# A fused block (recurrent attention, top-2 of 8 experts) on one core: old-key matmuls in eight pieces, another order on GpSimd, gathers by group of 128 rows, expert tiles from block 2

**Profiler page.** The page is one execution under the profiler, slowest core; times in us unless marked ns, Lnnn a source line. Parts: engine busy times, 40 slices in busy tenths (PEclk is TensorE's granted clock), DMA queues, the critical chain, the costliest instruction groups (busy, mean ns, idle before and its releaser), DMA issues.

```text
span 1081.2 us, 26710 instructions
## 1 busy us (share of the span) xinstructions
PE 702.2 (65%) x8094; PEld 646.8 (60%) x8094; DVE 643.1 (59%) x3274; ACT 442.0 (41%) x1529; POOL 411.4 (38%) x575
## 2 busy tenths in 40 slices
PE   2236112360796868585896969788768786769980
PEld 2125111260795857575786858678758775769970
DVE  5493434887648586878477786848758367231112
ACT  0341211322353535353481826347254462537650
POOL 7590233424120303054514506362460562637044
PEclk8558555675797868686897979789688885869985
DMA  9930000012250414042352615355253461447652
GB/s 170 146 110 4 3 18 19 21 22 79 67 136 26 125 39 123 27 112 91 100 154 70 191 44 160 87 141 163 71 150 96 117 174 28 142 143 198 183 161 65
DMA packets 116381, 107.39 MB, mean 99 GB/s; under 512 B 15985, under 2 KB 88625, under 8 KB 116242
## 3 DMA queue, kind: packets, MB, share of 16 engines
q1 hardware_dynamic: 104242, 84.30, 31.0%
q0 software_dynamic: 9920, 20.34, 6.3%
q10 hardware_dynamic: 2080, 1.05, 0.3%
HBM read 75.22 MB, written 27.26 MB: 95 GB/s over the span
## 4 chain that ended last, share of the span: by engine, by line
PE 39%; DVE 19%; POOL 14%; issue 9%; ACT 8%; SPq 5%; DMA 4%; ACTq 1%; POOLq 0%; DVEq 0%
PE ps_h L976 10%; PE ps_y L994 10%; PE ps_wide L930 5%; POOL xs_dram L614 4%; PE ps_wide L944 4%; POOL yc L635 3%; ACT hid L760 3%; DVE prod L1435 3%; DMA ring_rows<-v_rows 2%; PE ps_y L995 2%; SPq L399 2%; POOL xs_dram L620 2%; PE ps_scan L911 2%; DVE col L1442 2%; POOL x_sb L586 2%
## 5 line engine op out<-in xcount | busy, mean ns | idle before, releaser
L976 PE MATMUL ps_h<-x_T,w_cur 128*128 128x128 f32 x1360 | 192.2, 287 | 20.5 <-ACT hid L760 14.0
L994 PE MATMUL ps_y<-w_sb,hid 128*128 x1360 | 190.5, 285 | 20.2 <-ACT y_out L768 19.7
L760 ACT ACTIVATE hid<-ps_h,b_sb 128x128 f32<-128x128 f32 x680 | 195.1, 379 | 10.4 <-issue 7.6
L976 PEld LDWEIGHTS ps_h<-x_T,w_cur 128*128 128x128 f32 x1360 | 173.9, 199 | 34.7 <-issue 31.1
L635 POOL DMA_INDIRECT yc<-y_dram,y_slots x128 | 126.4, 987 | 168.0 <-issue 93.4
L994 PEld LDWEIGHTS ps_y<-w_sb,hid 128*128 128x128 f32 x1360 | 171.4, 198 | 26.9 <-issue 26.4
L598 POOL TENSOR_TENSOR rstd<-mv,eps_t 128x4 f32<-128x4 f32 x32 | 6.5, 204 | 388.8 <-DVE mv L1164 326.9
L614 POOL DMA_INDIRECT xs_dram<-h_rows,slots x128 | 126.5, 988 | 62.5 <-issue 42.3
L747 ACT ACTIVATE wgt<-cross 128x1 f32<-128x1 f32 (+3 forms) x192 | 61.8, 322 | 120.6 <-DVE cross L1447 73.4
L1433 DVE SCALAR_TENSOR_TENSOR prod<-wgt,cross 128x1 f32<-128x1 f32 (+3 forms) x192 | 33.3, 173 | 105.2 <-ACT wgt L747 100.1
L768 ACT ACTIVATE y_out<-ps_y 128x128 f32<-128x128 f32 x170 | 47.6, 280 | 117.7 <-PE ps_y L995 115.6
(11 more groups left out here) (219 smaller groups left out, 1388.7 us busy)
## 6 DMA issues: line engine op xcount, KB each, us to landing
w_cur<-in_L_ffn_W_dram SPq DMA_DIRECT2D x170, 256.0 KB
xg<-xs_dram SPq DMA_DIRECT2D x170, 64.0 KB
y_dram<-y_out SPq DMA_DIRECT2D x170, 64.0 KB, 2.6
x_sb<-in_L_attn_feature_dram SPq DMA_DIRECT2D x32, 128.0 KB, 10.6
out_dram<-yc SPq DMA_DIRECT2D x64, 64.0 KB
ring_rows<-v_rows SPq DMA_DIRECT2D x48, 64.0 KB
w_sb<-in_L_ffn_W_dram SPq DMA_DIRECT2D x8, 256.0 KB, 4.4
xs_dram<-h_rows,slots POOLq DMA_INDIRECT x128
```

The source lines that it names most:

```text
L760: m = act.activation(hid[:, i % 2, f, :], ps_h[:, i % 2, 128 * f:128 * (f + 1)], ACT.Relu, bias=b1_sb[:, e, f:f + 1])
L976: m = pe.matmul(ps_h[:, i % 2, 128 * f:128 * (f + 1)], w1_cur[:, i % WRING, 128 * f:128 * (f + 1)], x_T[:, i % 2, :], start=True, stop=True)
L994: pe.matmul(ps_y[:, 0:128], hid[:, i % 2, f, :], w2_sb[:, e, f, :], start=(f == 0), stop=False)
```

**Starting point.**

- time, median of 3 runs: 1,079.03 us (1,073.54 to 1,079.51)
- the profiled execution: its own time, its span: 1,083.22 us, 1,081.2 us
- busy: PE, PEld, DVE, ACT, POOL: 702.2, 646.8, 643.1, 442.0, 411.4 us
- mean granted TensorE clock: 0.768 of full speed
- chain that ended last, by engine: PE 39%, DVE 19%, POOL 14%, issue 9%, ACT 8%, SPq 5%, DMA 4%
- L930, old-key matmuls, in the chain: 5% of the span
- L614 and L635 (scatter, gather), busy: 126.5 us and 126.4 us, 128 instructions each
- POOL waiting for DVE's first statistics (L1164): 326.9 us in 15 waits
- start of the value matmuls (L944) of block 0, 1, ... 11: 220.8, 273.6, 340.9, 396.5, 451.4, 506.2, 574.8, 632.1, 688.4, 757.8, about 829, 901.4 us

**Task.**

```python
# x: (32, 256, 128); sa, ca, ga, sb, cb, gb: (32, 1, 128), from a small matmul
h = layernorm(x) * (1 + ca) + sa
q = h @ wq_w + wq_b
buf = h[:, :64]                                    # window of 64 values
for t in range(64, 256):                           # lax.scan
    ki = concat(buf, zeros)                        # 65 keys
    alpha = softmax((q[:, t, None] * ki) @ w2_w + w2_b)
    v = sum(alpha[:, :, None] * ki, axis=1)
    buf = concat(buf[:, 1:], v)
y = tanh(v_local) * h + h                          # v_local: first 64 of h, then the v's
x = x + ga * (layernorm(y) * ln_g + ln_b)
h = layernorm(x) * (1 + cb) + sb
s, e = top_k(h @ router_w + router_b, 2)           # two experts per position
gate = softmax(s)
out = x + gb * sum_k gate[k] * (relu(h @ W1[e[k]] + b1[e[k]]) @ W2[e[k]] + b2[e[k]])
```

**Patch.**

- The 128 old-key matmuls of a block, issued at tick 1, become eight pieces of 16 at ticks 4 to 11; ScalarE copies their result in two halves, at ticks 9 and 13, and no longer at tick 4.
- Expert tiles start in block 2, at tick 2 of each block, and none stands in ticks 17 to 20; the tail holds 38 in place of 36.
- GpSimd computes the second norm right after the scatter; the fill and then both gathers for the next block stand behind it. Before, one gather stood behind the scatter and ahead of the second norm, the other behind it. Blocks 8 and 9 are combined in block 12, and block 10 in the tail.
- Gathers go by group of 128 rows with a semaphore each; the combination and the store of results go by group too.
- SyncE loads one word per tile that holds row and expert, and no longer one for the row and one per eight tiles for the experts.

```diff
 NEXT_Q = STEP0 + 8
 FINAL = NSCAN
+OLD = 4
...
 TILE_TICKS = {
-    0: ((1, 16, 5), (2, 0, 9), (3, 0, 9), (4, 0, 8), (5, 0, 8)),
-    1: ((5, 17, 4), (6, 0, 12), (7, 0, 12), (8, 0, 11)),
-    2: ((8, 17, 4), (9, 0, 13), (10, 0, 14)),
-    3: ((10, 17, 4), (11, 0, 10), (12, 0, 9)),
-    4: ((12, 19, 2), (13, 0, 21)),
-    5: ((13, 21, 15),),
+    0: ((2, 2, 10), (3, 2, 10), (4, 2, 10), (5, 2, 9)),
+    1: ((6, 2, 13), (7, 2, 13), (8, 2, 13)),
+    2: ((9, 2, 14), (10, 2, 14), (11, 2, 3)),
+    3: ((11, 5, 11), (12, 2, 12)),
+    4: ((13, 0, 23),),
+    5: ((13, 23, 15),),
 }
-COMBINE = {6: (0, 1), 7: (2, 3), 9: (4, 5), 10: (6, 7), 11: (8, 9), 12: (10,), 13: (11, 12, 13, 14)}
+COMBINE = {6: (0, 1), 7: (2, 3), 9: (4, 5), 10: (6, 7), 12: (8, 9), 13: (10, 11, 12, 13, 14)}
...
         block = ctx.enter_context(nc.Block())
                                  v_rows[Q32 * g:Q32 * g + TB, :, :]).then_inc(s_ring, 16)
 
             def store_result(blk):
-                sp.wait_ge(s_res, blk + 1)
                 for g in range(G):
+                    sp.wait_ge(s_cmb, 4 * G * blk + 4 * g + 4)
                     sp.dma_start(out[GB * g:GB * (g + 1), TB * blk:TB * (blk + 1), :],
                                  yc[:, blk % 2, 0, g, :]).then_inc(s_out[blk % 2], 16)
 
...
-            word = [None]
+            words = {}
...
                 if i >= RING:
                     sp.wait_ge(s_xTp, i - RING + 1)
-                row = sp.value_load(x_row[0:1, i:i + 1], min_val=0, max_val=NROWS - 128)
-                sp.dma_start(xg[:, q, :], xs_dram[bass.ds(row, 128), :]).then_inc(s_xg[q], 16)
+                words[i] = sp.value_load(x_word[0:1, i:i + 1], min_val=0, max_val=8 * (NROWS // 128) - 1)
+                sp.dma_start(xg[:, q, :], xs_dram.rearrange("(r p) d -> r p d", p=128)[
+                    bass.ds(words[i] // 8, 1), :, :].rearrange("a p d -> p (a d)")).then_inc(s_xg[q], 16)
 
             def load_weights(i):
-                n, q = TILE_CHUNK[i], i % WRING
-                k = i - TILE0[n]
-                if k % 8 == 0:
-                    at = WORD0[n] + k // 8
-                    word[0] = sp.value_load(experts[0:1, at:at + 1], min_val=0, max_val=8 ** 8 - 1)
+                q = i % WRING
                 if i >= WRING:
                     sp.wait_ge(s_h1, i - WRING + 1 + SEED2)
-                e = word[0] // 8 ** (k % 8) % 8
+                e = words.pop(i) % 8
                 sp.dma_start(w1_cur[:, q, :], W1[bass.ds(e, 1), :, :].rearrange("a d f -> d (a f)")
                              ).then_inc(s_w1c[q], 16)
...
                     if s <= FINAL:
                         if comb and t == 10:
                             store_result(comb[0])
-                    elif t == 26:
-                        store_result(comb[0])
-                    elif t == 34:
-                        store_result(comb[1])
+                    elif t in (18, 26, 34):
+                        store_result(comb[(t - 18) // 8])
                 if s < FINAL:
                     store_values(s)
                     rows_stored(s + 1)
                 if s <= FINAL and len(comb) > 1:
                     store_result(comb[1])
-            for blk in COMBINE[FINAL + 1][2:] + REST:
+            for blk in COMBINE[FINAL + 1][3:] + REST:
                 store_result(blk)
...
                 pool.wait_ge(s_var, 3 * n_th)
                 pool.tensor_tensor(nmr[:, :], nmean[:, :], rstd[:, :], ALU.mult).then_inc(s_rs, 1)
 
-            def scatter(blk):
+            def scatter(blk, ks=range(2)):
...
                 pool.wait_ge(s_slot, blk + 1)
-                for k in range(2):
+                for k in ks:
                     for g in range(G):
...
                     pool.wait_ge(s_give[q], 16 * ring_uses(TILE0[n_th + 1], q, RING))
                 if blk >= 2:
                     pool.wait_ge(s_out[b], 16 * G * (blk // 2))
-                for k in range(2):
-                    for g in range(G):
+                for g in range(G):
+                    for k in range(2):
                         at = y_slots[:, k, G * blk + g:G * blk + g + 1]
-                        pool.indirect_dma_start(yc[:, b, k, g, :], None, y_dram[0:128 * TILE0[n_th + 1], :], bass.IndirectOffsetOnAxis(at, 0)
-                                                ).then_inc(s_yc[b], 16)
-
-            def dispatch(blk):
-                scatter(blk)
-                if blk in LAST:
-                    fill(LAST[blk])
+                        pool.indirect_dma_start(yc[:, b, k, g, :], None, y_dram[0:128 * TILE0[n_th + 1], :],
+                                                bass.IndirectOffsetOnAxis(at, 0)).then_inc(s_yc[b][g], 16)
 
             for blk in range(NSLOT - 1):
                 rstd_of(2 * blk + 1)
+                rstd_of(2 * blk + 2)
                 if blk:
-                    dispatch(blk - 1)
-                rstd_of(2 * blk + 2)
-            for s in range(FINAL + 1):
+                    scatter(blk - 1)
+            for s in range(FINAL):
                 blk = s + NSLOT - 1
                 rstd_of(2 * blk + 1)
-                dispatch(blk - 1)
-                if len(COMBINE.get(s, ())) > 1:
-                    gather(COMBINE[s][1])
+                scatter(blk - 1)
                 rstd_of(2 * blk + 2)
-                if s < FINAL and COMBINE.get(s + 1):
-                    gather(COMBINE[s + 1][0])
-            dispatch(NBLK - 1)
+                if blk - 1 in LAST:
+                    fill(LAST[blk - 1])
+                for nxt in COMBINE.get(s + 1, ())[0:2]:
+                    gather(nxt)
+            rstd_of(2 * NBLK - 1)
+            scatter(NBLK - 2, (0,))
+            rstd_of(2 * NBLK)
+            scatter(NBLK - 2, (1,))
+            fill(NCH - 2)
+            scatter(NBLK - 1)
+            fill(NCH - 1)
             for blk in COMBINE[FINAL + 1] + REST:
                 gather(blk)
...
-            def old_rows(s):
-                act.wait_ge(s_o_ps, s + 1 + SEED)
-                act.activation(o_rows[:, :, :], ps_wide[:, :].rearrange("p (b d) -> p b d", d=D),
+            def old_rows(s, half):
+                act.wait_ge(s_o_ps, 2 * s + half + 1 + SEED)
+                act.activation(o_rows[:, 4 * half:4 * half + 4, :],
+                               ps_wide[:, 512 * half:512 * (half + 1)].rearrange("p (b d) -> p b d", d=D),
                                ACT.Copy).then_inc(s_o, 1)
...
                     if scan:
-                        if t == STEP0 + 2:
-                            old_rows(s)
+                        if t in (OLD + 5, OLD + 9):
+                            old_rows(s, (t - OLD) // 8)
...
-            def weigh_old(s):
-                wait_apart(pe, s_rows, s + 1)
-                for b, k in BY_QUADRANT_KEYS:
-                        g, b8 = b // GB, b % GB
+            def weigh_old(s, b8):
+                if b8 == 0:
+                    pe.wait_ge(s_rows, s + 1)
+                for k in range(2):
+                    for g in range(G):
                         quad = slice(Q32 * g, Q32 * (g + 1))
                         m = pe.matmul(ps_wide[quad, D * b8:D * (b8 + 1)], prob_T[quad, b8, k, :],
                                       ring_rows[quad, k, b8, :], start=(k == 0), stop=(k == 1))
-                m.then_inc(s_o_ps, 1)
+                if b8 % 4 == 3:
+                    m.then_inc(s_o_ps, 1)
...
                 for half in range(2):
                     wait_apart(pe, s_coef, 2 * s + 1 + half)
                     if half == 0:
-                        pe.wait_ge(s_o, s + 1)
+                        pe.wait_ge(s_o, 2 * s + 2)
...
                     if scan:
                         if t == 1:
                             cross_scores(s)
-                            weigh_old(s)
+                        if OLD <= t < OLD + GB:
+                            weigh_old(s, t - OLD)
...
-                    m = dve.tensor_scalar(x_row[0:1, tiles], jump[0:1, 0:nt], float(ROW0[n] + E * REGION[n]), None,
-                                          ALU.min)
+                    m = dve.tensor_scalar(jump[0:1, 0:nt], jump[0:1, 0:nt], float(ROW0[n] + E * REGION[n]), 0.0625,
+                                          ALU.min, ALU.mult)
+                elif i == 19:
+                    m = dve.tensor_tensor(x_word[0:1, tiles], jump[0:1, 0:nt], exp_f[0:1, 0:nt], ALU.add)
...
-            def combine(i, blk, b, half):
-                g = i % G
+            def combine(i, blk):
+
+
+                b, g, at = blk % 2, i // 4, i % 4
                 y1, y2 = yc[:, b, 0, g, :], yc[:, b, 1, g, :]
-                if i == 0:
-                    dve.wait_ge(s_yc[b], 128 * half + 128)
-                if i >= G:
-                    dve.wait_ge(s_cmb, 15 * blk + i - G + 1)
-                if i < G:
-                    dve.tensor_scalar(y1, y1, g1_all[:, bass.ds(blk * G + g, 1)], None, ALU.mult).then_inc(s_cmb, 1)
-                elif i < 2 * G:
```

(66 more changed lines are left out.)

**Predicted.** From block 2 on, it took blocks to be bound by an in-order exchange between TensorE, ScalarE and VectorE. Its terms summed 45 + 20 + 18 - 58 - 1 = 24 us gained: 1,055 us, range 1,025 to 1,080.

**Outcome.** New time over old: 0.9716, so faster.

The kernel after the change takes 1,047.04 us (median of 4 runs, 1,043.71 to 1,050.08), the kernel before in the same series 1,078.71 us. The ratio is 0.9716, 95% interval 0.9672 to 0.9759: 31 us faster. The profiled execution took 1,043.71 us, its span is 1,041.8 us.

What follows compares the result with a forecast made beforehand.

Steps and rivals of the forecast that it cites:

- 45 us gained by the eight pieces: In each of 12 blocks, spreading the old-key matmuls from tick 4 on gains 3.5 to 4 us: 45 us.
- late gathers ahead of the first norm, 58 us lost: Both gathers before the next block's first norm make it late after blocks 5, 6, 8 and 9: 58 us lost.
- what the new order on GpSimd saves, 18 us in blocks 10 and 11: In blocks 10 and 11, second norm not behind fill and gather, first not held by a gather: about 18 us gained.
- the tile plan, 20 us: Without tiles in ticks 17 to 20, five stretches save 33 us, moved tiles give back about 13: 20 us gained.
- The end, 1 us: In the tail, two more ticks cost 5 us; combination by group shortens the last drain by 4 us.
- The strongest way to slower: TensorE takes back all spread matmuls, leaving 38 us; moved tiles gain nothing, late gathers cost 70 us: 1,094 us; slower 0.1.

**Why the prediction was right, and two steps of it wrong.**

The prediction was 1,055 us (1,025 to 1,080); 1,047 us were measured. That the sum held is luck: two misses of 45 us and more stood on opposite sides. A block here is one turn of the loop over the recurrence, of 21 ticks, and the value matmuls stand at its tick 18; the two norms of a position block are four short GpSimd instructions each.

**What the change gained, and from what.** The main cause is the tile plan together with the combination plan that goes with it: no tile any more in ticks 17 to 20, between the value matmuls and the next block, none before block 2, and position blocks 8 and 9 combined one block later. Alone, the two took the kernel before from 1,083 to 1,064 us (ratio 0.984, 17.5 us). What they do is seen in the two profiled executions, before and after the change. The way from the value matmuls to the first step of the next block fell from 22.4, 22.4, 24.4 and 19.4 us to 16.0, 16.3, 14.0 and 16.0 us where tiles had stood in it. In block 11 the first norm comes 14.2 us after the value matmuls and not 28.1 us, since no gather stands ahead of it; the combination plan does that, for the norm comes as soon with the old tile ticks put back (14.9 us). The two plans were not run apart. Adding the eight pieces, the groups in gather, combination and store, and the single word per tile brought the ratio to 0.979 (some 5 us, with intervals that overlap), and the new order on GpSimd brought it to 0.972 (some 8 us, 0 to 15 by the two intervals). The three make the 31 us. Since the old-key pieces alone moved nothing (1.000), the 5 us may come from the groups and the word, and they lie after block 11 (195.0 us against 201.1 us); that part was not run alone and stays open. The parts do not simply add up, as the next points show.

**Step that missed: 45 us gained by the eight pieces.** The prediction read a stall of 6.44 us of VectorE behind one piece of 128 matmuls and counted 3.5 to 4 us gained per block, since TensorE would take back most but not all. It took back all. On the kernel before, the pieces alone gained nothing (ratio 0.9998, 0.9974 to 1.0023), and in the kernel after, going back to one piece made it 27 us faster (0.947 against 0.972). A step of the recurrence with a tile lasts 2.12 us without a piece and 2.88 us with one. Over block 3 the steps that meet a piece or its copy cost 6.4 us more, and the stall that went was 5.1 us. In the ticks of the tiles TensorE had no room: between 334 and 344 us of the kernel after it was busy for 10.00 of 10.00 us. How much the pieces cost hangs on the rest of the change. Under the tile plan of before, where tiles start at tick 0, they cost 4 us (0.9865 against 0.9825), which the intervals do not tell from nothing. Under the new plans with GpSimd's order of before they cost nothing up to block 11: its value matmuls start at 860.8 us with the pieces (and the groups and words) and at 861.2 us without. The 27 us were seen only with both, the new plans and the new order. That one piece is cheap there because no tile stands behind it at tick 1 is argued from the plans and was not tried by itself. In the three blocks with a late norm the single piece ran within the wait; these blocks are 13.6 us shorter with it, blocks 2 to 6 and 11 together 15.8 us. Where there are no tiles, in block 1, the pieces gained 1.2 us.

**Step that held, with too large a sum: late gathers ahead of the first norm, 58 us lost.** It said that the gathers issued in blocks 5, 6, 8 and 9 make the first norm of blocks 6, 7, 9 and 10 late, by 5, 17, 19 and 17 us. After the value matmuls the first norm came 16.1, 30.1, 32.4 and 30.2 us later, where 13.7 us are usual: 2, 16, 19 and 17 us late, together 54 us. Not all of it is the change's: in block 9 the norm is 8 us late with the order of before too (21.8 us). With the second gather moved behind the next block's second norm the kernel took 1,011 us, 39 us less. The kernel after, faster as it is, carries this loss.

**Step that missed: what the new order on GpSimd saves, 18 us in blocks 10 and 11.** The 18 us are about there. In block 10 the second norm stood behind scatter, fill and a gather, 33.2 us after the first, and comes 18.9 us after it now; the step of the recurrence that waited for it took 14.4 us before and takes 5.0 us. Block 11 is 14.3 us shorter, though by the combination plan and the tile ticks, and not by the order: it lasts 58.3 us with either order. What failed is that the prediction looked only at blocks with tiles and had no term for the start and the end. With the second norm put back behind scatter and fill alone, the kernel lost 19.5 us (0.990 against 0.972). In the profiled executions the way from the very first norm to the first value matmuls grew from 98.5 to 112.1 us and block 1 by 8.1 us. At the end, the order moves the second norm of the last position block from 33.5 to 10.1 us behind the first, and the rest after block 11 lasts 174.1 us with the new order and 195.0 us with the old one, under this combination plan. So the order as a whole gained some 8 us where the prediction had a loss. This is the miss that the one on the pieces covered.

**Step that held: the tile plan, 20 us.** Put back in the kernel after, the old tile ticks cost 16 us (0.9865 against 0.9716); alone on the kernel before, new ticks and combination plan gained 17.5 us. The prediction counted 6.7 us for each of five stretches of tiles between the value matmuls and the next block, 33 us less 13. Four such stretches stand ahead of a block of the recurrence, the fifth ahead of the tail, and the four gave 6.4, 6.0, 10.5 and 3.4 us, 26 us. (The 12.5 and 19.2 us at which it has the ring rows land are the starts of their transfers of 3.3 and 3.5 us; the difference hardly changes.) One gain it did not name: with tiles up to ticks 14 and 15 the value matmuls of blocks 6 to 9 and 11 ran at a granted clock of 1.00 and not 0.50, 1.9 to 2.0 us in place of 3.7 us. From the last step to the end of these matmuls, blocks 6 to 11 take 6 us less in all. In the kernel after with one piece the new tile ticks are worth 38 us (0.9825 against 0.9469), which no sum of single terms had foreseen.

**The end, 1 us.** Two ticks more cost 4.6 us as foreseen (5 us). The drain behind the last gather fell from 9.8 us (1,071.4 to 1,081.2) to 7.8 us (1,034.0 to 1,041.8): 2 us for 4 us.

**The strongest way to slower.** TensorE did take back the spread matmuls, as the rival said, and more. The 38 us that the rival left for the wait for the ring rows, 3.2 us in each of 12 blocks, were too many, for the page before has 26.0 us of it in all. It was outweighed by the two plans and by the norm order at the start and at the end, which the rival did not hold either.

**What to carry to other kernels.**

A stall behind one long batch is only worth cutting up if the engine has room in the ticks that receive the pieces: compare the stall (5 to 6 us here) with the growth of those ticks (0.8 us in a typical one of eight), and look first whether the batch could run within a wait that is there anyway. On an in-order engine that issues DMAs and also computes small values on the chain, list for each such value what stands ahead of it, in every phase of the program, start and end included; here a move of four short instructions ahead of eight issues gained 7 us in each of two blocks of the start, and a gather that waits for a store made the next norm 16 us late. Measure the parts of a change alone and left out: this one gained 31 us, 57 us (0.947) with its pieces put back together, and 70 us (0.935) with its pieces kept and the second gathers issued later.

**What the runs showed of the hardware.**

Granted TensorE clock in stretches of the kernel after (us, busy time of PE, PEld, DVE, ACT and POOL with instructions, PEclk, DMA share, GB/s): the wait for the late norm of block 7, the first steps behind it, the steps after those; then block 3, its first steps with a tile and the later steps shown above.

```profile
547.00:566.00 19.00, 0.00 (x0) 0.00 (x0) 2.23 (x18) 1.80 (x6) 10.15 (x13) 0.50 0.23 63
566.00:569.00 3.00, 2.50 (x22) 1.88 (x23) 3.00 (x21) 1.17 (x5) 2.09 (x4) 0.50 0.18 52
571.00:578.00 7.00, 7.00 (x84) 6.10 (x88) 4.97 (x35) 4.20 (x18) 3.11 (x4) 1.00 0.60 185
327.20:330.60 3.40, 3.40 (x26) 2.62 (x26) 3.36 (x25) 0.88 (x3) 2.54 (x3) 0.50 0.53 165
334.40:341.00 6.60, 6.60 (x80) 5.87 (x80) 3.34 (x26) 3.70 (x16) 0.96 (x1) 1.00 0.55 169
```

The first eight tile matmuls of block 7 and of block 3, and eight later ones of block 3:

```profile
567.88 2.08 PE L975 MATMUL ps_h<-x_T,w_cur 128*128 128x128 f32 x8
...
328.58 2.08 PE L975 MATMUL ps_h<-x_T,w_cur 128*128 128x128 f32 x8
...
336.43 1.16 PE L975 MATMUL ps_h<-x_T,w_cur 128*128 128x128 f32 x8
```

Behind the late norm TensorE had stood still for 21.86 us, the granted clock was 0.50 (1.2 GHz of 2.4 GHz), and the first eight tile matmuls took 2.08 us; later ones at 1.00 took 1.16 us. This is no price of the late norm: in block 3, where nothing is late and TensorE had stood still for 4.91 us, the first eight took 2.08 us at 0.50 as well. The Trainium skill, "TensorE: Matmul & The Clock Gate", section "What's actually happening", says that the idle default is the throttled level and that activity releases it; the rows agree.

Where the tiles stand in a block also sets the clock at its end. Block 6, the last stretch ahead of the value matmuls and these matmuls themselves, first in the kernel before, then in the kernel after:

```profile
568.00:574.80 6.80, 2.53 (x23) 2.20 (x21) 6.43 (x29) 1.28 (x4) 5.12 (x6) 0.90 0.51 147
574.80:578.50 3.70, 3.67 (x16) 3.48 (x16) 3.16 (x15) 0.20 (x1) 1.66 (x2) 0.50 0.21 53
```

```profile
526.00:532.60 6.60, 5.74 (x51) 5.45 (x50) 6.24 (x28) 4.37 (x16) 5.08 (x6) 1.00 0.77 217
532.60:534.60 2.00, 1.98 (x17) 1.85 (x16) 1.76 (x9) 0.28 (x1) 0.99 (x2) 1.00 0.89 257
```

Before, TensorE was busy for 2.53 us of the 6.80 us ahead of them, and the value matmuls ran at 0.50; after, with tiles until shortly before, it was busy for 5.74 of 6.60 us, and they ran at 1.00. With the tile ticks of before put back in the kernel after they take 3.7 us again, and with the two plans alone on the kernel before 2.0 us.

One size is surprising: a piece of 16 matmuls with 0.64 us of its own lengthened a step by 0.76 us, so nothing of it was hidden although TensorE was busy for only 65% of the span; in the ticks that received the pieces it was busy throughout.
